# The first attention batch's preparation among the experts' last chunks, and a projection that waits for its two halves one after the other

## What was changed

PE's order around the first attention batch changes. The preparation of batch 0 (`normalised_T(0)`, `keys_values(0)`, `queries(0, ...)`, the biases, `queries_T(0, ...)`, `keys_T(0)`, `scores(0, 0)`) is placed between the `gate_up` of chunks 15 to 19, and the `down` of chunks 15 to 19 comes after `scores(0, 0)`, the last four of them after `scores(0, 1)`. The fourth group's sum moves to another PSUM bank (`bk[5]`), and batch 0's keys, values and biases use `bk[0]`. The orders of DVE, ACT and POOL are changed to match; among other things the fourth group's residual sum and layer norm come later on DVE, after the softmax sums of batch 0. The written-out orders of the first and the last batches change in many places; `step` keeps its order on every engine. `project` now waits for the second half of `oT` only ahead of its fifth product.

```diff
-        GATE, UP, Y = (bk[1], bk[2]), (bk[3], bk[4]), (bq[:, 0, :], bq[:, 1, :])
+        GATE, UP, Y = (bk[1], bk[2]), (bk[3], bk[4]), (bq[:, 1, :], bq[:, 0, :], bq[:, 1, :], bk[5][:])
...
# PE
-            for n in range(15, CHUNKS):
-                gate_up(n)
-                down(n - 2)
-            down(CHUNKS - 2)
-            down(CHUNKS - 1)
...
             def project(m):
                 if not live(m):
                     return
                 pe.wait_ge(c_oT[0], m + 1)
-                pe.wait_ge(c_oT[1], m + 1)
                 if later(m):
                     pe.wait_ge(c_out, m)
                 else:
                     pe.wait_ge(one["a_xnT"], NG)
                 for c in range(PAIRS):
+                    if c == PAIRS // 2:
+                        pe.wait_ge(c_oT[1], m + 1)
                     last = mm(PB[:, 0:H], oT[:, m % 2, c, :], wo[:, c, :], start=(c == 0), stop=(c == PAIRS - 1))
                 last.then_inc(t_out, 1)
...
-            pe.wait_ge(m_gs, CHUNKS)
-            pe.wait_ge(m_hu, CHUNKS)
-            pe.wait_ge(one["a_relT"], 1)
             pe.wait_ge(l_att, L_ATT)
-            pe.wait_ge(d_bias, 16 * HGS)
+            gate_up(15)
+            down(13)
             normalised_T(0)
+            down(14)
+            keys_values(0)
+            queries(0, 0)
+            gate_up(16)
             biases(0)
             queries(0, 1)
-            queries(0, 0)
-            keys_values(0)
             biases(1)
+            gate_up(17)
             biases(2)
-            normalised_T(1)
+            gate_up(18)
             biases(3)
+            queries_T(0, 0)
+            gate_up(19)
+            queries_T(0, 1)
             keys_T(0)
-            queries_T(0, 0)
-            queries_T(0, 1)
+            queries(1, 0)
+            scores(0, 0)
             keys_values(1)
-            scores(0, 0)
             queries(1, 1)
-            queries(1, 0)
+            down(15)
             scores(0, 1)
-            normalised_T(2)
-            queries_T(1, 0)
+            down(16)
+            down(17)
+            down(18)
+            down(19)
             probs_T(0, 0)
...
# ACT
             normalised_T(0)
+            keys_values(0)
+            gate(15)
+            squared_queries(0, 0)
             biases(0)
+            token_deviation(1)
             squared_queries(0, 1)
-            squared_queries(0, 0)
-            keys_values(0)
+            gate(16)
             biases(1)
             norm_seeds(0)
+            gate(17)
             biases(2)
             unit_keys(0)
+            gate(18)
+            token_deviation(2)
+            biases(3)
+            queries_T(0, 0)
+            gate(19)
             keys_T(0)
...
# DVE
-            residual(NG - 1)
-            token_sums(NG - 1)
+            residual(1)
+            token_sums(1)
             null_query_weights()
-            centre(NG - 1)
+            centre(1)
+            variance(1)
+            residual(2)
+            query_norms(0, 0)
+            gated(15)
+            token_sums(2)
+            key_norm(0)
+            deviation(1)
             query_norms(0, 1)
-            query_norms(0, 0)
-            key_norm(0)
             scaled_norms(0)
+            gated(16)
+            centre(2)
             inverse_norms(0, 1)
             inverse_norms(0, 2)
             inverse_norms(0, 3)
             unit_queries(0, 0)
+            gated(17)
+            variance(2)
             unit_queries(0, 1)
+            gated(18)
+            gated(19)
             null_logits(0)
-            variance(NG - 1)
             biased_null_logits(0)
+            deviation(2)
             biased_scores(0, 1)
             biased_scores(0, 0)
...
             inverse_sums(0, 1)
-            null_logits(1)
+            residual(NG - 1)
             probs_T(0, 0)
-            deviation(NG - 1)
+            token_sums(NG - 1)
+            sums(0, 2)
+            centre(NG - 1)
...
# POOL
+            null_queries()
+            squares(1)
+            normalised(1)
+            weighted(15)
+            squares(2)
+            value_differences(0)
+            weighted(16)
+            null_shifts(0, 0)
+            weighted(17)
+            weighted(18)
+            normalised(2)
```

More of the change, by code:

```diff
@@ L377, in down @@
                         pe.wait_ge(l_down, L_DOWN)
-                    if q >= 2:
-                        pe.wait_ge(m_x1, q - 1)
-                    mm(Y[q % 2], zrow[:, 0:128], zrow[:], start=True, stop=False, skip_group_check=True)
+                    if q == 2:
+                        pe.wait_ge(m_x1, 1)
+                    if q == 3:
+                        pe.wait_ge(one["v_relT"], 1)
+                    mm(Y[q], zrow[:, 0:128], zrow[:], start=True, stop=False, skip_group_check=True)
                 if c < EC:
@@ L385, in down @@
                 for i in range(GB):
-                    last = mm(Y[q % 2][:, i * H:(i + 1) * H], hh[:, n % SLOTS, i * T:(i + 1) * T], wd[:, c, :],
+                    last = mm(Y[q][:, i * H:(i + 1) * H], hh[:, n % SLOTS, i * T:(i + 1) * T], wd[:, c, :],
                               start=False, stop=(c == MC - 1), skip_group_check=True)
@@ L523, in queries @@
                 else:
-                    pe.wait_ge(m_x1, NG)
+                    pe.wait_ge(m_x1, 2 + half)
                 mm(bq[:, half, :], xT[:, m * T:(m + 1) * T], wq[:, half * 512:(half + 1) * 512], start=True,
@@ L531, in keys_values @@
                     return
-                if later(m):
+                pe.wait_ge(one["a_xnT"], m // GB + 1)
+                if m > 1:
                     pe.wait_ge(c_kT, m)
+                elif m == 1:
+                    pe.wait_ge(m_hu, CHUNKS)
                 else:
                     pe.wait_ge(one["v_wkvn"], 1)
-                mm(MB[:, 0:NH + 2 * D], xT[:, m * T:(m + 1) * T], wkvn[:], start=True, stop=True).then_inc(t_kv, 1)
+                mm((MB if later(m) else bk[0])[:, 0:NH + 2 * D], xT[:, m * T:(m + 1) * T], wkvn[:], start=True,
+                   stop=True).then_inc(t_kv, 1)
             def queries_T(m, half):
@@ L551, in keys_T @@
                 pe.wait_ge(c_kk, m + 1)
-                tr(MB[:, 0:T], kk[:].rearrange("p r d -> p (r d)"), ident).then_inc(t_kT, 1)
+                if not later(m):
+                    pe.wait_ge(one["a_bias"], HGS)
+                tr((MB if later(m) else bk[0])[:, 0:T], kk[:].rearrange("p r d -> p (r d)"), ident).then_inc(t_kT, 1)
             def project(m):
@@ L586, in normalised_T @@
                 pe.wait_ge(m_xn, g + 2)
-                if g > 1:
+                if g == 0:
+                    pe.wait_ge(one["a_relT"], 1)
+                elif g == 1:
+                    pe.wait_ge(m_hu, CHUNKS)
+                else:
                     pe.wait_ge(one["a_xnT"], g)
-                bank = bk[1] if g == 0 else PB
+                bank = bk[0] if g == 0 else PB
                 for i in range(GB):
@@ L594, in biases @@
             def biases(g):
[L596 to L599, removed]
-            pe.wait_ge(m_gs, CHUNKS)
-            pe.wait_ge(m_hu, CHUNKS)
-            pe.wait_ge(one["a_relT"], 1)
+                if g == 0:
+                    pe.wait_ge(d_bias, 16 * HGS)
+                    pe.wait_ge(c_kv, 1)
+                else:
+                    pe.wait_ge(one["a_bias"], g)
@@ L623, in _ @@
             scores(0, 1)
-            normalised_T(2)
-            queries_T(1, 0)
+            down(16)
+            down(17)
+            down(18)
+            down(19)
             probs_T(0, 0)
             keys_T(1)
+            queries_T(1, 0)
+            normalised_T(1)
+            probs_T(0, 1)
+            scores(1, 0)
             queries_T(1, 1)
-            scores(1, 0)
-            probs_T(0, 1)
             queries(2, 0)
+            keys_values(2)
             queries(2, 1)
+            probs_T(0, 2)
@@ L633, in _ @@
             values(0, 0)
-            probs_T(0, 2)
+            normalised_T(2)
+            probs_T(0, 3)
             scores(1, 1)
-            probs_T(0, 3)
-            keys_values(2)
+            values(0, 1)
             normalised_T(3)
-            values(0, 1)
             probs_T(1, 0)
@@ L643, in _ @@
             keys_T(2)
+            probs_T(1, 1)
             queries_T(2, 1)
-            probs_T(1, 1)
-            keys_values(3)
             scores(2, 0)
             queries(3, 0)
-            queries(3, 1)
+            keys_values(3)
             probs_T(1, 2)
@@ L652, in _ @@
             probs_T(1, 3)
+            queries(3, 1)
             scores(2, 1)
@@ L666, in _ @@
             values(B - 3, 0)
+            queries(B - 1, 1)
             keys_values(B - 1)
             probs_T(B - 3, 3)
-            queries(B - 1, 1)
+            scores(B - 2, 1)
             values(B - 3, 1)
-            scores(B - 2, 1)
+            probs_T(B - 2, 0)
             project(B - 3)
-            probs_T(B - 2, 0)
             queries_T(B - 1, 0)
@@ L682, in _ @@
```

(168 more changed lines are left out.)

79 lines of the change are left out of this document (22 added, 57 removed).

## The program it belongs to

```python
# experts: 8 of width 64, top 2 of them weighted by the router, and a shared one of width 128
gp = leaky(x @ w_gate[e]); up = x @ w_up[e]
y = sum_e weight[t, e] * ((gp * up) @ w_down[e]) + leaky(x @ sw_gate) * (x @ sw_up) @ sw_down
x = x + y
# attention: 16 heads of 64, one key and value head, one extra null key and value
xn = layernorm(x) * g_norm
q = l2norm(xn @ Wq) * q_scale;  k = l2norm([null_k, xn @ Wk]) * k_scale;  v = [null_v, xn @ Wv]
p = softmax(8 * q @ k.T + relative_bias, masked)
x = x + layernorm((p @ v) @ Wout) * g_out
```

## Baseline

| what | before |
|---|---|
| median of 3 runs | 309.38 us (309.09 to 309.73) |
| the profiled execution's own time | 308.63 us |
| its span in the profile | 306.7 us |
| PE busy | 273.0 us (89% of the span) |
| DVE busy | 246.6 us (80%) |
| ACT busy | 213.4 us (70%) |
| POOL busy | 143.7 us (47%) |
| the chain that ended last | PE 67%, DVE 18%, issue 8%, ACT 2%, POOL 2% |

### Profiler output for the unedited kernel

The page is one execution under the profiler, slowest core; times in us unless marked ns, Lnnn a source line. Parts: engine busy times, 40 slices in busy tenths (PEclk is TensorE's granted clock), DMA queues, the critical chain, the costliest instruction groups (busy, mean ns, idle before and its releaser), DMA issues.

```text
span 306.7 us, 7195 instructions
## 1 busy us (share of the span) xinstructions
PE 273.0 (89%) x1910; PEld 182.6 (60%) x1910; DVE 246.6 (80%) x1157; ACT 213.4 (70%) x823; POOL 143.7 (47%) x270
## 2 busy tenths in 40 slices
PE   2999989999969898999999999999999999998761
PEld 1745546657446665675766756667675766756541
DVE  2459878698889989989898898989889898879730
ACT  2132313223689888988988989898988988987841
POOL 0406054775114345554636455373554636435662
PEclk9999999999999999999999999999999999999998
DMA  7549385050000000000000000000000000000000
GB/s 180 130 107 235 93 187 137 4 138 0 0 3 0 4 1 9 12 3 10 0 11 13 0 12 1 12 10 0 13 0 11 2 11 10 3 0 3 10 10 17
DMA packets 13643, 10.73 MB, mean 35 GB/s; under 512 B 3850, under 2 KB 12706, under 8 KB 13220
## 3 DMA queue, kind: packets, MB, share of 16 engines
q1 hardware_dynamic: 11204, 9.63, 12.7%
q10 hardware_dynamic: 2400, 0.66, 1.0%
HBM read 9.16 MB, written 1.13 MB: 34 GB/s over the span
## 4 chain that ended last, share of the span: by engine, by line
PE 67%; DVE 18%; issue 8%; ACT 2%; POOL 2%; DMA 1%; SPq 0%; POOLq 0%; DVEq 0%; ACTq 0%
PE bk L480 10%; PE bk L513 9%; PE bk L494 8%; PE bq L525 8%; PE bk L564 7%; PE bq L544 5%; PE bq L386 4%; PE bk L368 4%; PE bk L371 4%; DVE ssb L1284 3%; PE bk L475 3%; DVE bk L1284 2%; PE bk L536 2%; DMA cond<-in_cond 1%; DVE qh L1371 1%
## 5 line engine op out<-in xcount | busy, mean ns | idle before, releaser
L804 ACT ACTIVATE pr<-ssb,nm 128x128 f32<-128x128 f32 x256 | 98.8, 389 | 1.1 <-DVE nm L1295 1.1
L1711 POOL TENSOR_TENSOR pr<-pr,rden 128x512 f32<-128x512 f32 x64 | 66.6, 1040 | 37.6 <-DVE rden L1313 37.5
L1284 DVE CUSTOM_DVE_ANT_0 ssb<-bk,bias 128x128 f32<-128x128 f32 x256 | 65.3, 315 | 9.6 <-PE bk L480 9.4
L1321 DVE COPY pT<-bk 128x512 f32<-128x512 f32 x64 | 44.1, 689 | 9.5 <-PE bk L494 9.3
L804 ACT ACTIVATION_READ_ACCUMULATOR pr<-ssb,nm 128x1 f32 x256 | 48.5, 189 | 0.0
L494 PE MATMUL bk<-const,pr 128*128 128x128 f32 x256 | 40.0, 279 | 1.2 <-POOL pr L1711 1.1
L564 PE MATMUL bk<-wo,oT 128*128 128x128 f32 x256 | 32.4, 280 | 7.8 <-issue 6.9
L513 PE MATMUL bk<-pT,kvs 128*64 128x256 f32 x256 | 34.7, 390 | 3.5 <-DVE pT L1321 2.5
L480 PE MATMUL bk<-kT,qT 64*128 64x128 f32 x512 | 37.2, 285 | 0.0
L564 PEld LDWEIGHTS bk<-wo,oT 128*128 128x128 f32 x256 | 29.8, 192 | 11.2 <-issue 11.1
L494 PEld LDWEIGHTS bk<-const,pr 128*128 128x128 f32 x256 | 28.4, 140 | 13.0 <-POOL pr L1711 7.5
(11 more groups left out here) (174 smaller groups left out, 469.0 us busy)
## 6 DMA issues: line engine op xcount, KB each, us to landing
cb<-coef_scratch SPq DMA_DIRECT2D x6, 512.0 KB, 6.5
xa<-in_x SPq DMA_DIRECT2D x4, 256.0 KB, 5.7
cb<-coef_scratch SPq DMA_DIRECT2D x4, 256.0 KB, 4.6
biasr<-relbias_scratch SPq DMA_DIRECT2D x4, 256.0 KB, 4.1
out<-ores SPq DMA_DIRECT2D x16, 64.0 KB, 1.5
wq<-in_L_cond_Wq SPq DMA_DIRECT2D x1, 512.0 KB, 5.1
wo<-in_L_cond_Wout SPq DMA_DIRECT2D x1, 512.0 KB, 6.1
rows<-in_p_rows SPq DMA_DIRECT2D x1, 304.0 KB, 5.1
```

The costliest lines, as they stand in the source:

```text
L804: last = fn(pr[:, g, i, :], ssb[:, g, i, :], ACT.Exp, scale=-1.0, bias=nm[:, m % 2, h:h + 1], accum_out=rsum[:, m % 2, h:h + 1])
L1284: last = v.tensor_tensor_reduce(ssb[:, g, i, :], SB[g % 2][:, i * T:(i + 1) * T], bias[:, h, :], 1.0, 3e38, ALU.add, ALU.min, SB[g % 2][:, ...
L1321: v.tensor_copy(pT[:, g, :], PTB[:]).then_inc(c_pT[g], 1)
L1711: g_.tensor_tensor(pr[:, g], pr[:, g], by_head, ALU.mult).then_inc(e_pn[g], 1)
```

## Timing with the edit

Run time went down by 0.88%.

The changed kernel took 306.61 us (median of 6 runs, 306.06 to 307.66) against 309.26 us for the kernel before (median of 6 runs, 309.0 to 310.18): 2.65 us less, ratio 0.9912 with a 95% interval from 0.989 to 0.9934.

What follows compares the result with a forecast made beforehand. PE has no gap until 75 us and DVE is the limit from 86 to 97 us; PE's gaps of 3.5 us bound the beginning's saving. The sum was 309.38 - 2.0 - 0.8 = 306.6 us, range 304.6 to 308.6 us.

Steps and rivals of the forecast that it cites:

- The beginning: Where experts end and attention begins: batch 0's chain moves to free DVE and ACT, downs fill PE's gaps; 2.0 us saved.
- The end: Last projection: half of its records fit into PE's 0.82 us wait for the second half of oT; 0.8 us saved.
- The loop: Projection in each step: the 0.57 us wait only moves behind it, as query transposes wait for qh; nothing counted.
- The other side: 60 to 80 us: PE waits for batch 0's chain, some 5.3 us of gaps; 310.4 us in all; chance of slower 0.09.

## Afterwards

### Why the prediction was right, and what was mis-sized

The prediction was 306.6 us and the measured time 306.61 us. The two places of the gain and the loop's nothing were right; that the sum came out to 0.01 us is luck, as errors in its terms cancelled.

**Main cause.** The gain has two nearly equal parts. The beginning, from the small relative-bias product to the loop, became 1.32 us shorter (75.29 to 73.97 us; some 0.2 us of that may be the execution's), because five of the experts' downs are kept for later gaps of PE, so that batch 0's first scores come 4.74 us earlier (20.55 instead of 25.29 us behind that product); with the five downs in front of these scores the beginning took 78.60 us. The end, from the query transposes of the loop's last step to the end of the last projection, became 1.19 us shorter (34.59 to 33.40 us): 0.91 us because the projections, the last above all, no longer wait for the second half of their input, and 0.28 us by the new order of the last batches. With the projection's split wait and the new end put into the kernel before, the end took 33.41 us and the beginning 75.32 us, so the two parts are independent. Together with 0.06 us given back in the loop and 0.07 us won behind the last projection, the traces give 1.32 + 1.19 - 0.06 + 0.07 = 2.5 us of the 2.65 us between the medians.

**The end: right.** I took 0.8 us for the split wait at the last projection, from the 0.82 us that PE waited there. With the wait for both halves put back into the changed kernel, the 0.82 us returned and the end took 0.91 us longer, 0.80 of them at the last projection.

**The loop: right.** I counted nothing for the loop, though PE waited there 0.55 us in every step ahead of the projection, because the query transposes behind it need DVE's `qh` at the same time. With the split wait alone in the kernel before, PE's wait moved behind the projection (0.81 us for `qh`), and the stretch of ten steps took 131.50 us against 131.48. In the changed kernel the chain of waits runs in a step from DVE's reading of the scores over its norms to `qh`, the query transposes and the next scores, past the projection; a wait of PE outside that cycle is worth nothing.

**The beginning: right in kind, too large.** I took 2.0 us, of PE's gaps of 3.5 us as the most that could be saved; it was 1.32 us. This is the term that was mis-sized. From 59 to 97 us PE's idle time fell only from 3.51 to 2.52 us: behind 86 us it still waited 1.10 us for POOL's first normalised probabilities and 0.70 us for two products of DVE, and 0.64 us were new. The mechanism was that batch 0's chain moves to where DVE is free and the downs fill PE's later gaps. The second half of that is shown: with the five downs moved back in front of the first scores, DVE stood idle for 4.01 us, PE later for 4.32 us with nothing to do, and the kernel took 312.21 us against 309.70 us for the kernel before, slower by 0.78% (0.53 to 1.04%). The first half gave less than I took it for. Up to 86 us DVE was busy for 21.1 us of 27 in the changed kernel and 21.4 before: in its new order it waits 2.09 us for POOL's product of the null key and the query weights and 1.15 us for POOL's squares, so the idle time moved from 75 to 86 us to 59 to 66 us. PE waited 0.64 us for the bias table's way through DRAM. The gain in busy time appears only behind 86 us, where up to 104 us PE's idle time fell from 3.31 to 2.57 us and DVE's from 0.73 to 0.19 us, although this execution had reached the small product 0.42 us later. That DVE's waits for POOL are what kept the beginning from 2 us was not tried. Moving the first bias product one place on, to hide PE's 0.64 us, gained nothing: waits of 0.38 and 0.69 us took its place, and the beginning took 74.20 us, against 73.97 and 74.15 us in two executions with the product where it was. Nor does any run separate the moved preparation and downs from the new orders of batches 1 to 3, which changed with them; that these took no part of the 1.32 us is not shown.

**Not in the sum: the end's order.** I had no term for the rearranged last batches; they gave 0.28 us. That and the 0.11 us by which the split wait gave more than 0.8 us, 0.39 us together, made up for more than half of the 0.68 us that I had taken too much for the beginning. The 0.29 us left lie within what the medians can tell: the traces give 2.5 us and the medians 2.65 us, and the kernel before, 309.38 us in the sum, had a median of 309.26 us over six runs.

**The other side.** I feared that PE would wait between the last chunks for batch 0's chain, with some 5.3 us of gaps between 60 and 80 us. There was 0.7 us, nearly all of it the 0.64 us for the bias table. From 67.72 us to the downs behind the second scores PE ran without a wait, because chunk products that need nothing of batch 0 stand between its steps.

### What to carry to other kernels

Where one stage is full on one engine and the next is a chain over others, put the chain's steps between independent pieces of the first stage, and hold back those of its pieces that nobody needs yet as fillers for the second stage; which pieces are held back decides the gain, and here it decided its sign. The Trainium skill's page "Perfetto Trace Analysis", section "Identifying Performance Opportunities", says that kernels whose most-contended engine changes over time may gain by interleaving the regimes; these traces agree, with a beginning that is 1.32 us shorter with the downs behind the first scores, and show that another interleaving makes it 3.31 us longer. A wait that recurs in every step is worth nothing if the next instruction has to wait for another engine at the same time, while the same wait at the very end can be worth its whole length: here 0.02 us over ten steps, no more than equal stretches differ by, and 0.80 us for a last wait of 0.82 us. And a difference of 0.2 us between two traces is a gain only if it arises where the two kernels differ: between two kernels that differ in the split wait alone the beginning differed by 0.18 us, and the delay arose 40 us ahead of the first projection.

### What the hardware showed that I had not expected

The granted clock of PE, at its upper level from the experts to the last projection in five of the seven profiled executions, fell in the middle of the other two. With the downs first, PE waited 4.32 us for the first probabilities, and behind that wait it ran at the lower level. The stretches of that kernel:

```profile
86.00:90.00 4.00, 2.67 (x24) 1.53 (x22) 3.73 (x22) 2.29 (x9) 1.20 (x2) 1.00 0.00 0
90.00:94.00 4.00, 0.30 (x6) 0.11 (x2) 3.96 (x29) 2.72 (x15) 0.64 (x2) 0.68 0.00 0
94.00:98.00 4.00, 3.37 (x15) 3.09 (x16) 3.96 (x10) 3.01 (x14) 1.61 (x2) 0.50 0.00 0
98.00:102.00 4.00, 4.00 (x32) 2.64 (x30) 3.24 (x21) 2.57 (x9) 2.04 (x2) 0.97 0.00 0
```

Four transposes took 1.12 us there and 0.66 us in the changed kernel. With the split wait alone in the kernel before, the clock was 0.50 from 282 to 285 us, though PE had been busy for 3.86 of the 5 us before 281 and its longest wait in them was 1.01 us; the kernel before had 3.81 of 5 us busy in the same place and kept its clock. What set it off there stays open. It cost that execution 0.96 us, as much as the edit won, so that a gain of 0.9 us could not be read from the medians, but from the traces, stretch by stretch. The mean granted clock of the twelve executions of that kernel went from 0.987 to 0.998, and their spans from 309.7 to 306.3 us.
